# Predicated copies over the digits of a tile's number, the mask inside the scores' second product, and a first projection in two halves

**Trace summary.** The page is one execution under the profiler, slowest core; times in us unless marked ns, Lnnn a source line. Parts: engine busy times, 40 slices in busy tenths (PEclk is TensorE's granted clock), DMA queues, the critical chain, the costliest instruction groups (busy, mean ns, idle before and its releaser), DMA issues.

```text
span 1249.4 us, 14726 instructions
## 1 busy us (share of the span) xinstructions
PE 1203.8 (96%) x5874; PEld 1003.3 (80%) x5874; DVE 765.1 (61%) x1049; ACT 499.9 (40%) x717; POOL 85.6 (7%) x141
## 2 busy tenths in 40 slices
PE   6999999999999999999999999999999999999982
PEld 4888888878888888888888888888778888789971
DVE  5332258885765756747657567543455347788887
ACT  4321334454433532443435325402223225567761
POOL 3000000000000000000000000000010011413421
PEclk9999999999999999999999999999999999999995
DMA  5222021232142141331421421331423200100001
GB/s 206 73 98 99 1 101 60 109 135 102 35 169 101 39 164 68 102 125 45 145 92 36 166 102 68 136 116 53 173 79 113 90 35 34 34 1 18 19 1 34
DMA packets 16581, 105.45 MB, mean 84 GB/s; under 512 B 2432, under 2 KB 2560, under 8 KB 4736
## 3 DMA queue, kind: packets, MB, share of 16 engines
q1 hardware_dynamic: 16224, 104.48, 23.3%
q0 software_dynamic: 288, 0.02, 0.1%
HBM read 102.38 MB, written 2.11 MB: 84 GB/s over the span
## 4 chain that ended last, share of the span: by engine, by line
PE 90%; DVE 5%; ACT 2%; POOL 1%; issue 1%; DMA 0%; POOLq 0%; DVEq 0%; ACTq 0%
PE psum L1669 53%; PE psum L1813 23%; PE psum L2059 4%; PE psum L2043 2%; PE psum L1766 2%; PE psum L2010 1%; PE psum L2015 1%; PE psum L2020 1%; PE psum L1679 1%; PE psum L2023 1%; PE psum L1970 1%; PE psum L1704 0%; POOL slot L515 0%; ACT slot L571 0%; DVE xs L1538 0%
## 5 line engine op out<-in xcount | busy, mean ns | idle before, releaser
L1669 PE MATMUL psum<-slot,xT 128*128 128x512 f32 x1776 | 450.5, 391 | 0.9 <-issue 0.9
L1669 PEld LDWEIGHTS psum<-slot,xT 128*128 128x128 f32 x1776 | 332.6, 188 | 69.4 <-issue 1.3
L1669 PE MATMUL psum<-xT,slot 128*128 128x512 f32 x744 | 172.3, 392 | 0.6 <-POOL slot L515 0.6
L1813 PE MATMUL psum<-slot,qT 128*128 128x512 f32 x680 | 163.7, 392 | 2.3 <-DVE slot L1088 1.3
L1669 PEld LDWEIGHTS psum<-xT,slot 128*128 128x128 f32 x744 | 138.9, 188 | 30.0 <-POOL slot L515 1.0
L1813 PEld LDWEIGHTS psum<-slot,qT 128*128 128x128 f32 x680 | 126.5, 188 | 28.8 <-issue 3.3
L1813 PE MATMUL psum<-slot,qs 128*128 128x512 f32 x504 | 118.4, 390 | 0.0
L658 ACT CAST slot<-slot_raw 128x2048 fp32r<-128x2048 f32 x39 | 74.9, 1919 | 100.2 <-PE psum L1669 55.9
L1813 PEld LDWEIGHTS psum<-slot,qs 128*128 128x128 f32 x504 | 94.5, 188 | 19.6
L1669 PE MATMUL psum<-xslot,xT 128*128 128x512 f32 x240 | 93.6, 390 | 0.0
L1088 DVE TENSOR_TENSOR slot<-slot_raw,slot 128x2048 fp32r<-128x2048 f32 x39 | 89.0, 2287 | 4.8 <-ACT slot L658 3.6
(11 more groups left out here) (241 smaller groups left out, 1429.9 us busy)
## 6 DMA issues: line engine op xcount, KB each, us to landing
slot_raw<-in_keys_dram SPq DMA_DIRECT2D x25, 1024.0 KB, 4.7
slot_raw<-in_values_dram SPq DMA_DIRECT2D x17, 1024.0 KB, 4.8
xslot_raw<-in_values_dram SPq DMA_DIRECT2D x15, 1024.0 KB, 4.8
xslot_raw<-in_keys_dram SPq DMA_DIRECT2D x7, 1024.0 KB, 4.9
xres<-in_x_dram SPq DMA_DIRECT2D x8, 512.0 KB, 4.3
raw<-in_wq_dram SPq DMA_DIRECT2D x4, 1024.0 KB, 6.5
raw<-in_wk_dram SPq DMA_DIRECT2D x4, 1024.0 KB, 4.8
raw<-in_wv_dram SPq DMA_DIRECT2D x4, 1024.0 KB, 4.8
```

The lines of the kernel that those rows point to most:

```text
L1669: ins = nc.tensor.matmul(dst, st(a), mov(c), start=first and n == 0, stop=last and n == 2, skip_group_check=shared)
L1813: ins = nc.tensor.matmul(psum[:, bank0 + m, :], q_part(f, a, c, m), half_rows(k_buf(g, (K_LO if b else K_HI)[f]), c), start=first and b == ...
```

**Old kernel.**

- time, median of 3 runs: 1248.84 us (1248.83 to 1251.44)
- the profiled execution: 1251.18 us, its span 1249.4 us
- granted TensorE clock, mean: 0.987
- PE / PEld busy: 1203.8 us (96%) / 1003.3 us (80%)
- DVE / ACT / POOL busy: 765.1 us (61%) / 499.9 us (40%) / 85.6 us (7%)
- the chain that ended last: PE 90%, DVE 5%, ACT 2%, POOL 1%
- last stretch, 1235 to 1250 us: PE 1.29 us busy, DVE 10.19 us

**Task.**

```
# block 2: query block i (128) attends to keys [i*128 - 64, (i+1)*128 + 64);
# the first, the last and the 62 tokens of largest |q| of a head attend to all keys
scores = einsum(q, k) / sqrt(64); probs = softmax(scores); ctx = einsum(probs, v)
# block 3
xf = layernorm(layernorm(x)) * gamma + beta
tile_scores = sign(xf) @ tile_sigs.T          # 64 tiles of 16 features, slope signs
tile_idx = argmax over the tiles of the best cluster (8 clusters of 8 tiles)
x_slice = xf[tile_idx*16 : tile_idx*16 + 16]
u = clip((x_slice - mn) / (mx - mn + 1e-8), 0, 1 - 1e-6)   # extremes over the tile's tokens
gi = int(u * 16)
delta = (bases[tile, j, gi] + slopes[tile, j, gi] * (u*16 - gi)) * output_scale[tile]
out = x + delta placed at the slice
```

**Change tried.**

- A masked copy of the queries (`qmask`) is built for tiles 1 to 3: the query in its own 64 rows, zeros in the others, and row i of those from `local`. The key remainder gets the matching mask rows (`outside`). The second product of a score then carries the mask, and the flag products of tiles 1 to 3 go away.
- GpSimd also multiplies by the slope signs, ahead of ScalarE's sign. For the last tile VectorE still does it, after the sign.
- The chosen tile's number is computed from the maximum, split into six binary digits, and the slice is taken by six copies that each halve the width.
- In the lookup GpSimd makes the bits and the remainder; two scalings are merged into others.
- The first two projections run in two halves of 256 tokens, between the turns of the tiles.

```diff
+QMASK_AT = {11: (1, 0), 12: (1, 1), 18: (2, 0), 20: (2, 1), 34: (3, 0), 36: (3, 1)}
...
+            sp.wait_ge(local_ready, 1)
+            for i in range(1, NT):
+                sp.wait_ge(qmask_clear, 2 * i)
+                for par in range(2):
+                    row = (1 - par) * HD + i
+                    sp.dma_start(qmask[row:row + 1, i - 1, par::2, :].bitcast(F32),
+                                 local[par:HEADS:2, i * P:(i + 1) * P].bitcast(F32)).then_inc(qmask_rows[i], 16)
...
+            nc.gpsimd.memset(outside[:], 0.0).then_inc(outside_step, 1)
+            pool.wait_ge(outside_step, 1)
+            nc.gpsimd.affine_select(out=outside[:], in_=outside[:], compare_op=ALU.is_ge, fill=FAR, base=P // 2,
+                                    pattern=[[1, T]], channel_multiplier=-P).then_inc(outside_step, 1)
+            pool.wait_ge(outside_step, 2)
+            nc.gpsimd.affine_select(out=outside[:], in_=outside[:], compare_op=ALU.is_ge, fill=FAR,
+                                    base=P + P // 2 - 1, pattern=[[-1, T]],
+                                    channel_multiplier=P).then_inc(outside_ready, 1)
+            pool.wait_ge(outside_ready, 1)
...
+            def clear(i):
+                if i == 1:
+                    pool.wait_ge(proj_ready, A_SK + NC)
+                if i == NT - 1:
+                    pool.wait_ge(k_stacked, NC)
+                    pool.wait_ge(proj_out, A_SK + NC)
+                nc.gpsimd.memset(qmask[HD:P, i - 1, 0::2, :].bitcast(F32), 0.0).then_inc(qmask_clear, 1)
+                pool.wait_ge(qmask_clear, 2 * i - 1)
+                nc.gpsimd.memset(qmask[0:HD, i - 1, 1::2, :].bitcast(F32), 0.0).then_inc(qmask_clear, 1)
+                pool.wait_ge(qmask_clear, 2 * i)
+            def mask_odd(j):
+                nc.gpsimd.tensor_copy(klo_odd[0:HD, j, :], outside[:]).then_inc(odd_masked, 1)
+                pool.wait_ge(odd_masked, j + 1)
             def affine(i):
                 if i == 0:
                     pool.wait_ge(affine_full, 32)
+                    pool.wait_ge(ssign_ready, 1)
                 pool.wait_ge(xff_ready, i + 1)
                 nc.gpsimd.tensor_tensor(xff, xff, gam, ALU.mult).then_inc(gamma_done, 1)
                 pool.wait_ge(gamma_done, i + 1)
-                nc.gpsimd.tensor_tensor(xff, xff, bet, ALU.add).then_inc(xf_ready, 1)
+                nc.gpsimd.tensor_tensor(xff, xff, bet, ALU.add).then_inc(beta_done, 1)
+                pool.wait_ge(beta_done, i + 1)
+                nc.gpsimd.tensor_tensor(signs, xff, ssign.bitcast(F32), ALU.mult).then_inc(xf_ready, 1)
                 pool.wait_ge(xf_ready, i + 1)
             for u in range(AHEAD):
                 flags(u)
-            for i in range(NT):
-                for h in range(HEADS):
-                    if HEADS * i + h + AHEAD < NU:
-                        flags(HEADS * i + h + AHEAD)
-                    if i >= 1:
-                        if h == 5:
-                            rsqrt_pair(i - 1)
-                        if h == 8:
-                            affine(i - 1)
+            for u in range(AHEAD, HEADS):
+                flags(u)
+                if u in (5, 6):
+                    clear(u - 4)
+                if u >= 8:
+                    mask_odd(u - 8)
+            clear(NT - 1)
+            for i in range(NT - 1):
+                rsqrt_pair(i)
+                affine(i)
             rsqrt_pair(NT - 1)
+            pool.wait_ge(scaled_ready, 1)
+            for n in range(4):
+                half = GRID / 2.0 / 2 ** n
+                rest = ubuf[:, 1] if n == 0 else ubuf[:, 6]
+                nc.gpsimd.tensor_scalar(ubuf[:, 2 + n], rest, half, half, ALU.is_ge, ALU.mult).then_inc(bits_ready, 1)
+                pool.wait_ge(bits_ready, 2 * n + 1)
+                nc.gpsimd.tensor_tensor(ubuf[:, 6], rest, ubuf[:, 2 + n], ALU.subtract).then_inc(bits_ready, 1)
+                pool.wait_ge(bits_ready, 2 * n + 2)
...
-            for t in range(NT + 1):
-                if t < NT:
+            for pair in ((0, 1), (2, 3)):
+                for t in pair:
                     normalise(t, t)
-                if t >= 1:
+                for t in pair:
                     for hf in range(2):
-                        natural(T_X + 2 * (t - 1) + hf, xT, t - 1, hf, 6, 8)
+                        natural(T_X + 2 * t + hf, xT, t, hf, 6, 8)
...
+            def qmask_rest(i, par):
+                if i == 1 and par == 0:
+                    act.wait_ge(proj_ready, A_SK + NC)
+                if i == NT - 1:
+                    act.wait_ge(k_stacked, NC)
+                    act.wait_ge(proj_out, A_SK + NC)
+                rows = slice(par * HD, (par + 1) * HD)
+                nc.scalar.copy(qmask[rows, i - 1, par::2, :],
+                               qstack[rows, par::2, i * P:(i + 1) * P].bitcast(F32)).then_inc(qmask_copied, 1)
...
-                nc.scalar.activation(signs, xff, ACT.Sign).then_inc(sign_ready, 1)
+                nc.scalar.activation(signs, signs.bitcast(F32), ACT.Sign).then_inc(sign_ready, 1)
...
-            def stack_lo(j):
+            def mask_even(j):
                 dve.wait_ge(piece_lo, SK + 4)
                 dve.wait_ge(proj_out, A_SK + j + 1)
-                odd = klo[HD:P, j, :].bitcast(F32)
-                V.tensor_copy(klo_odd[HD:P, j, :], odd).then_inc(odd_kept, 1)
-                V.tensor_copy(klo_odd[0:HD, j, :], odd).then_inc(odd_kept, 1)
+                V.tensor_copy(klo_odd[HD:P, j, :], klo[HD:P, j, :].bitcast(F32)).then_inc(odd_kept, 1)
                 dve.wait_ge(hs_ready, 2 * j + 2)
-                dve.wait_ge(odd_kept, 2 * j + 2)
-                V.tensor_copy(klo[HD:P, j, :], klo[0:HD, j, :].bitcast(F32)).then_inc(lo_stacked, 1)
+                dve.wait_ge(odd_kept, j + 1)
+                dve.wait_ge(outside_ready, 1)
+                V.tensor_copy(klo[HD:P, j, :], outside[:]).then_inc(even_masked, 1)
...
-                    dve.wait_ge(sign_ready, i + 1)
-                    if i == 0:
-                        dve.wait_ge(ssign_ready, 1)
-                    chain.link(V.tensor_tensor(signs, signs.bitcast(F32), ssign.bitcast(F32), ALU.mult))
                 elif step == 7:
+                    if i < NT - 1:
+                        dve.wait_ge(sign_ready, i + 1)
...
-                    chain.link(V.tensor_scalar(oh, tsc[:], small[:, 1:2], None, ALU.is_equal))
+                    V.tensor_scalar(number[:], small[:, 0:2], -1.0, 2.0 * BOOST, ALU.mult, ALU.add).then_inc(dve_step, 1)
+                    V.tensor_scalar(oh, tsc[:], small[:, 1:2], None, ALU.is_equal).then_inc(dve_step, 1)
+                    chain.n += 2
+                    dve.wait_ge(dve_step, chain.n - 1)
+                    chain.link(V.tensor_tensor(digits[:], number[:].unsqueeze(2).to_broadcast([P, 2, 3]),
+                                               places[:].unsqueeze(1).to_broadcast([P, 2, 3]), ALU.bitwise_and))
                 elif step == 10:
-                    x3 = xff.rearrange("p (t j) -> p t j", t=TILES)
-                    chain.link(V.tensor_tensor(x3, x3, oh32.unsqueeze(2).to_broadcast(tiles3), ALU.mult))
+                    for n in range(3):
+                        width = HALF >> n
+                        chain.link(V.copy_predicated(xff[:, 0:width], digits[:, 0, n:n + 1].to_broadcast([P, width]),
+                                                     xff[:, width:2 * width]))
                 elif step == 11:
-                    chain.link(V.tensor_reduce(xs[:, i, :], xff.rearrange("p (t j) -> p j t", t=TILES), X, ALU.add))
+                    for n in range(3):
+                        width = 4 * SLICE >> n
+                        chain.link(V.copy_predicated(xff[:, 0:width], digits[:, 1, n:n + 1].to_broadcast([P, width]),
+                                                     xff[:, width:2 * width]))
+                    chain.link(V.tensor_copy(xs[:, i, :], xff[:, 0:SLICE]))
...
-                V.tensor_reduce(tmm[:, 1, i:i + 1], bank[:, 2 * P:3 * P], X, ALU.max)
-                V.tensor_copy(ohT[:, i, :], bank[:, 0:P]).then_inc(mm_taken, 1)
-            beside = {5: (1,), 6: (2,), 12: (6,), 13: (7,), 14: (8,), 15: (9,)}
-            beside_later = {0: (10,), 1: (11,), 2: (12,)}
+                chain.link(V.tensor_reduce(tmm[:, 1, i:i + 1], bank[:, 2 * P:3 * P], X, ALU.max))
+                if i < NT - 1:
+                    V.tensor_copy(ohT[:, i, :], bank[:, 0:P]).then_inc(mm_taken, 1)
+            beside = {5: (1,), 6: (2,), 12: (7,), 14: (8,), 15: (9,)}
+            beside_later = {0: (10, 11), 1: (12,)}
...
-            dve.wait_ge(mm_taken, NT)
             V.tensor_reduce(gath[:, 1:2], tmm[:, 0, :], X, ALU.min)
             V.tensor_reduce(gath[:, 2:3], tmm[:, 1, :], X, ALU.max).then_inc(gath_ready, 1)
+            V.tensor_copy(ohT[:, NT - 1, :], psum[0:TILES, turn_bank(NT - 1), 0:P]).then_inc(mm_taken, 1)
             dve.wait_ge(picked, NT)
```

(159 more changed lines are left out.)

7 lines of the change are left out of this document (2 added, 5 removed).

**Effect.** The kernel now needs 0.61% less time.

| | kernel before | changed kernel |
|---|---|---|
| time, median | 1251.44 us of 5 runs (1248.83 to 1252.20) | 1243.09 us of 5 runs (1243.02 to 1243.38) |
| ratio | | 0.9939, 95% interval 0.9928 to 0.9951 |
| profiled execution, its span | 1251.18 us, 1249.4 us | 1243.02 us, 1241.2 us |
| first exponential of the 64 pairs | 1078.44 us | 1075.29 us |
| first to last exponential | 130.59 us | 127.60 us |

The three lower rows come from the two traces: 3.15 us were gained ahead of the pairs, 2.99 us in them and 2.06 us behind them, 8.2 us of span.

The account below looks back on a forecast made before the run. The prediction took TensorE to bound the kernel through the last head, then VectorE's chain. From 1248.8 us it subtracted 5 (heads), 2 (start) and 3 (tail) for 1238.8 us, between 1234 and 1243.5.

Parts of the forecast that it names:

- from the start to the last head the kernel is bound by TensorE: Start and attention heads: TensorE sets the time, busy 31.78 of 32 us in the heads; afterwards VectorE's chain does.
- 0.14 to 0.19 us for each of 48 heads, 7 to 9 us: Heads of query tiles 1 to 3: TensorE time saved by dropping the flag products and a weight load.
- The charge of 3 us for new stalls on ScalarE: Heads: 3 us given back for ScalarE's six copies and GpSimd's third multiply ahead of the sign.
- the 5 us net: Heads: the gain left from 7 to 9 us after 3 us were charged for stalls.
- the sum: Whole kernel: gains of 5 us in heads, 2 us at start, 3 us in tail, taken from 1248.8 us.
- The start, forecast at 2 us: First projections: half of the tokens begin some 5 us sooner, in twice as many, shorter products; 2 us gained.
- The tail, forecast at 3 us: After the last head: cheaper selection, operations leaving VectorE's chain and an earlier gather together save 3 us.
- The selection: Tail: six predicated copies, one small copy and the digits cost 2.5 us; two such tiles save 1.2 us.
- The lookup: Tail: bit and remainder operations leave VectorE's chain, saving about 1.5 us with the merged scalings.
- The earlier gather: Tail: starting the gather earlier saves 0.3 us.

**Why the prediction was right in direction and wrong in its heads.**

**The measured outcome and its cause.** The change brought the traced span from 1249.4 to 1241.2 us. The largest single part is the start, 3.15 us: half of the first two projections runs while the last two token tiles are still being normalised and turned, and both end at about 30.3 us in place of 33.5 us. With only the start put back the changed kernel took 1245.89 us in place of 1243.09 us. The 64 attention pairs gave 2.99 us and the tail 2.06 us.

**The step that failed: "from the start to the last head the kernel is bound by TensorE", and so 0.14 to 0.19 us for each of 48 heads, 7 to 9 us.** The price was right for TensorE alone: its own sequence got shorter from 1.99 to 1.79 us a pair. But with the flag products left out of the kernel before and nothing else changed, the 64 pairs went from 130.59 to 129.23 us, 1.36 us, and the whole kernel's ratio was 0.9992 (0.9982 to 1.0001). What held many of the pairs was VectorE's queue: with its maximum taken over half of the columns and TensorE's work unchanged, the pairs took 2.58 us less. VectorE's busy share, 26.48 of 32 us, looked like slack and was not: it is an average over heads in which VectorE runs without a gap and heads in which it waits. Between the maxima of heads 4 to 6 it has, besides the maximum and bias (0.83 us each time), an addition and two statistics passes of 0.7 us each and small ones, and the next pair's bias stands behind them; the maxima are 2.11 and 2.00 us apart. Busy TensorE, 31.78 of 32 us, was no proof either: without the flag products it was busy 29.81 of 32 us, and the tile's sixteen pairs took 32.20 us in place of 32.45 us. The Trainium skill, "Perfetto Trace Analysis", Identifying the Most-Contended Engine, says that matmul busy time is a poor measure of how close TensorE is to its limit, since matmuls are pipelined; the trace agrees that they are, a score product shows 0.40 us where the next one starts 0.24 us later (1170.62 and 1170.86 us in the kernel before).

**The charge of 3 us for new stalls on ScalarE** was wrong as well, in the other way. The stalls were there as described: GpSimd's third multiply ended 0.8 us after ScalarE had come to the sign, and two exponentials were 3.0 us apart. Yet with the sign one head later the pairs took only 0.23 us less, and without the six copies 0.38 us less. These stalls were mostly made up within the next few heads, whose gaps were shorter for it. So the 5 us net that the forecast gave the heads came nearer to the 2.99 us than its mechanism deserves: a saving taken several times too large had a charge set against it that was mostly not due, and part of the 2.99 us came from edits that the sum did not have. That is luck.

**Relief of VectorE beside the heads was not in the sum at all.** With the multiply by the slope signs back on VectorE the pairs took 128.26 us, 0.66 us more. With the maximum taken over 256 of 512 columns they took 125.02 us (this shortens VectorE's queue and the way to the exponential at once; the two were not separated). So the 2.99 us are, as far as the runs show, about 1.4 us from the flag products (measured in the kernel before) and 0.7 us from that multiply; the remaining 0.9 us (the selection by copies, one copy fewer per pair of heads, an addition moved by a head) were not tried one by one, and the parts need not add up.

**The start, forecast at 2 us,** was mis-sized: it gave 3.15 us between the two traces. Executions with a faster start say the same: the kernel before without flag products had its first exponential at 1076.23 us, the changed kernel with the shorter maximum at 1072.89 us, 3.3 us apart, of which the shorter maximum can be some 0.3 us. But a forecast in absolute time depends on which execution one takes. The time of the kernel before falls near 1248.8 or near 1251.2 us. In the trace that the forecast read (1251.18 us) sixteen products took 6.18 us; in another execution of the same start code they took 3.92 us, and the pairs began 2.2 us earlier. The forecast took its terms from a slow start and subtracted them from 1248.84 us, the median of three runs, two of which (1248.84 and 1248.83 us) were of the fast kind by their times.

**The tail, forecast at 3 us,** gave 2.06 us. The selection was priced nearly right: 0.5 us saved with the digits in each of two tiles, where the forecast had 0.6 us (from VectorE's search for the best tile score to the extremes of the slice it took 3.70 us before and 3.18 us after). The lookup was mis-sized: from the gather's input to the finished values it took 9.3 us before (1232.32 to 1241.65) and 8.4 us after (1224.96 to 1233.35), 0.9 us and not 1.5. GpSimd needs 0.92 us for a bit and its remainder, and VectorE waited 0.43 us for the fourth bit. The earlier gather gave 0.2 us of the 0.3 us, and 0.13 us were lost behind the finished values.

**The sum.** The three gains lie one behind the other and add up in the trace. The forecast of 1238.8 us was 4.3 us below the measured 1243.09 us, roughly 2.0 us of it in the heads, 0.9 us in the tail and 2.3 us in the base (1248.84 us in place of the traced 1251.18 us), with 1.15 us the other way at the start.

**What to carry to other kernels.**

In a pipeline over several engines that each take their instructions in order, compare the gaps between one engine's repeated instruction (here the exponentials) pair by pair with each engine's queue at that place; here the engine with 83% over the stage set many of the gaps, and taking 2 us of 32 off the one with 99% gained 0.25 us of that tile. Before you price a saving on the busiest engine, look whether the wait of the next engine ends on it in the heads that are slow. And subtract terms read from a trace from that trace's own execution's time, not from a median that may belong to another kind of start.

**What the runs showed of the hardware.**

The same start code ran at two rates from execution to execution. In the kernel before sixteen products of 512 columns took 6.18 us in one trace (0.39 us each, weight loads 0.33 us) and 3.92 us in another; with the old start in the changed kernel they took 6.75 us, at a granted clock of 0.50, that is 1.2 GHz, up to about 26.4 us. In the kernel before the clock has no record ahead of 24.9 us, where the full clock begins and the products quicken; from 20 to 24 us it made nine products, as many as the old start did at the recorded 1.2 GHz, while the faster trace made 17. That it was the clock in the kernel before too is likely, and not recorded. In all three TensorE had been doing only turns with pauses before. The Trainium skill, "TensorE: Matmul & The Clock Gate", Part 1, says that how many products at a kernel's start run at the lower clock differs from run to run; the runs agree: of the five executions with the old start in the changed kernel three had a mean granted clock of 0.983 or 0.984 and two one of 0.987, and the traced one, 0.983, had 10 us at 1.2 GHz in its start. The halved start fills those pauses with products: eight turns took 1.91 us at 16.7 us and 1.03 us at 19.7 us in the changed kernel, whose five runs lay within 0.4 us; kernels with the same start went faster yet in some executions (1.19 us for the first eight half products, in place of 2.05 us).

A predicated copy within SBUF is cheap for its width: 512, 256 and 128 columns took 1.55 us together and 64, 32 and 16 took 0.68 us, each with its wait for the one before. GpSimd took 2.37 us for a product of 128x1024 that VectorE did in 1.22 us, and 0.43 us for a compare and scale of 128x64, where VectorE took 0.20 us for an instruction with two operations (a maximum and a minimum) of that size.
